# Decoder layer on one core: a quarter of the regrouping transfers issued by ScalarE, keys dealt in runs of 32

**Trace summary.** How to read it: one execution, slowest core, us unless ns; L and a number is a source line. 1 busy time by engine, 2 the same in 40 slices (tenths; PEclk the granted TensorE clock), 3 DMA queues, 4 the chain that set the end, 5 groups by cost and what they waited for, 6 DMA issues and landing times.

```text
span 1606.9 us, 23677 instructions
## 1 busy us (share of the span) xinstructions
PE 1397.2 (87%) x6662; PEld 1147.4 (71%) x6663; DVE 992.7 (62%) x1631; ACT 670.6 (42%) x1426; POOL 611.2 (38%) x513
## 2 busy tenths in 40 slices
PE   4877888898988888989889957898999999999996
PEld 4755766676766666767666735677899888888995
DVE  5635867777868777778687846765633322332554
ACT  2324545454545454545454533443323443543221
POOL 0003444444544444545444674102270332241332
PEclk9998999999999999999999988998999999999998
DMA  4336676767676767676766440003252344343453
GB/s 160 133 112 196 170 202 169 205 177 198 185 202 174 210 162 211 173 204 182 195 175 188 115 112 14 1 1 121 87 214 83 126 139 168 135 143 115 146 161 104
DMA packets 135967, 239.76 MB, mean 149 GB/s; under 512 B 33041, under 2 KB 61713, under 8 KB 130162
## 3 DMA queue, kind: packets, MB, share of 16 engines
q1 hardware_dynamic: 116194, 138.93, 31.3%
q10 hardware_dynamic: 9648, 57.68, 11.0%
q0 software_dynamic: 10080, 42.61, 7.7%
HBM read 120.49 MB, written 43.12 MB: 102 GB/s over the span
## 4 chain that ended last, share of the span: by engine, by line
SPq 43%; PE 24%; DMA 10%; issue 8%; DVE 7%; ACT 4%; POOL 2%; ACTq 0%; DVEq 0%; POOLq 0%
SPq L566 36%; PE bank L294 7%; PE bank L296 6%; PE bank L295 6%; DMA picked<-sorted_rows,choice_row 4%; DMA rows<-sorted_rows 3%; DMA regroup<-probs 2%; SPq L578 2%; SPq L570 2%; SPq L576 1%; PE bank L1526 1%; DVE block_t L1041 1%; DVE xnT L984 1%; POOL picked L743 1%; DVE xn L969 1%
## 5 line engine op out<-in xcount | busy, mean ns | idle before, releaser
L657 POOL TENSOR_TENSOR pT<-block_t,pT 128x512 fp32r<-128x512 f32 x256 | 328.1, 1289 | 380.3 <-ACT pT L753 380.3
L1041 DVE STREAM_TRANSPOSE block_t<-regroup 128x512 f32<-128x512 f32 x256 | 280.9, 1097 | 122.1 <-DMA regroup<-probs 119.9
L806 ACT ACTIVATE probs<-bank,negmax 128x512 f32<-128x512 f32 x256 | 176.3, 689 | 424.8 <-DVE negmax L1053 246.6
L294 PE MATMUL bank<-ew,xT 128*128 128x352 f32 (+1 forms) x544 | 182.2, 335 | 2.0 <-DVE xT L984 1.8
L1053 DVE TENSOR_REDUCE negmax<-bank 128x1 f32<-128x512 f32 x256 | 173.5, 678 | 14.1 <-PE bank L296 13.8
L296 PE MATMUL bank<-ew,xT 128*128 128x352 f32 (+1 forms) x544 | 176.3, 324 | 0.0
L295 PE MATMUL bank<-ew,xT 128*128 128x352 f32 (+1 forms) x544 | 176.0, 324 | 0.0
L294 PE MATMUL bank<-ckvT,qT 128*128 128x512 f32 x256 | 110.8, 433 | 65.0 <-ACT probs L806 50.0
L753 ACT ACTIVATE pT<-block_t 128x512 fp32r<-128x512 f32 x256 | 158.4, 620 | 3.8 <-PE bank L296 2.9
L702 POOL TENSOR_TENSOR ew<-ew_raw,ew 128x1408 f32 (+5 forms) x29 | 65.4, 2278 | 191.5 <-ACT ew L753 191.4
L294 PE MATMUL bank<-pT,ckv 128*128 128x512 f32 x256 | 112.8, 441 | 18.4 <-POOL pT L657 18.4
(11 more groups left out here) (198 smaller groups left out, 3083.8 us busy)
## 6 DMA issues: line engine op xcount, KB each, us to landing
regroup<-probs SPq DMA_DIRECT2D x1024, 64.0 KB, 2.0
cqT<-cq_latents ACTq DMA_DIRECT2D x30, 1536.0 KB, 8.2
inv_row<-inverse_sums SPq DMA_DIRECT2D x64, 256.0 KB, 3.4
sorted_rows<-zero_rows SPq DMA_DIRECT2D x56, 256.0 KB, 3.7
ew_raw<-gate_up_w POOLq DMA_DIRECT2D x10, 1408.0 KB, 6.0
rows<-sorted_rows SPq DMA_DIRECT2D x36, 256.0 KB
sorted_rows<-y_out ACTq DMA_DIRECT2D x36, 256.0 KB, 2.0
rows<-xn SPq DMA_DIRECT2D x32, 256.0 KB
```

The source lines that it names most:

```text
L294: pe.matmul(acc, lhs[1], rhs[0], start=first, stop=False)
L657: pool.tensor_tensor(pT[:, 1, j, :], block_t[:, j], f32(pT[:, 0, j, :]), ALU.subtract).then_inc(pt_low, 1)
L806: act.activation(probs[:, (u + 1) % 2, :, s, :], bank[s % 2][:].rearrange("p (a k) -> p a k", a=G), ACT.Exp, bias=negmax[:, n % 8:n % 8 + ...
L1041: dve.transpose(block_t[:, j].rearrange("p (b r) -> p b r", r=32), regroup[:, w % 2].rearrange("p g t (k j) -> p (g t) j k", j=QT)[:, :, j ...
```

**Timings so far.**

| what | value |
|---|---|
| median of 3 runs (lowest, highest) | 1616.56 us (1609.32, 1616.56) |
| the profiled execution | 1608.49 us, span 1606.9 us, mean granted clock 0.963 |
| busy in the span: TensorE, VectorE, ScalarE, GpSimd | 1397.2, 992.7, 670.6, 611.2 us |
| share of the chain that ended last: SyncE's queue; its L566 (regrouping issues) | 43%; 36% |
| block transposes (L1041, VectorE) | 256, 1097 ns each |
| regrouping transfers (L566) | 1024 of 64 KB, 2.0 us from issue to landing |
| zero-fill transfers (L578) | 56 of 256 KB, 3.7 us from issue to landing |
| latent loads on ScalarE's queue | 30 of 1536 KB, 8.2 us from issue to landing |

**Task.**

```python
def reference(x, ctx_1024, ...):
    x = x + attn(layernorm(x), ...)       # the part that the change touches
    x = x + xattn(layernorm(x), ctx_1024, ...)
    x = x + ffn(layernorm(x), ...)        # top-2 of 8 experts, and shared experts
    return x

def attn(hidden, ...):                    # b = 4, s = 512, H = 16, D = 128
    c_kv = hidden @ W_DKV.T + b           # 128 wide
    k = (c_kv @ W_UK.T + b).reshape(b, s, H, D)
    v = (c_kv @ W_UV.T + b).reshape(b, s, H, D)
    c_q = hidden @ W_DQ.T + b             # 384 wide
    q = (c_q @ W_UQ.T + b).reshape(b, s, H, D)
    probs = softmax(einsum("bqhd,bkhd->bhqk", q, k) / sqrt(D))
    attn = einsum("bhqk,bkhd->bqhd", probs, v).reshape(b, s, H * D)
    return attn @ W_O.T + b
```

**Patch.** Of the 16 regrouping transfers of a unit, the four with d = 0 (source and target in the same partitions) are issued by ScalarE, between the first and the second exponential of an iteration; SyncE issues the other twelve. Keys are dealt to blocks as `(j k)`, so that a transpose reads runs of 32 contiguous elements; to match, GpSimd copies the key latents into a new buffer `keys` in dealt order, two copies per batch entry, and TensorE turns them from there. The 56 zero-fill transfers move out of the units into the loop of latent spills, 14 per batch entry.

```diff
--- before.py
+++ after.py
@@ -117,6 +117,7 @@
         projb = sb("projb", [P, 1 + KQ], F32, early)
         xnT1 = sb("xnT1", [P, 2, 2, KD, S], F32R, early)
         xn1 = sb("xn1", [P, QT, D], F32, early)
+        keys = sb("keys", [P, 2, S], F32, early)
         early.close()
 
 
@@ -214,6 +215,7 @@
         ob_ready = sem("ob_ready")
         obias_added = sem("obias_added")
         turned = sem("turned")
+        keys_dealt = sem("keys_dealt")
         turned_high = sem("turned_high")
         turned_low = sem("turned_low")
 
@@ -462,6 +464,10 @@
                 before.get(u, none)()
                 iteration(u, 0)
 
+        def move_quarter(eng, slot, g, a):
+
+            eng.dma_start(regroup[32 * a:32 * a + 32, slot, g], probs[32 * g:32 * g + 32, slot, a]).then_inc(regrouped[slot], 16)
+
         def pv_bank(v):
 
             return bank[5 if v % 2 else 3]
@@ -540,6 +546,7 @@
             for b in ORDER[1:]:
                 load_x(b)
 
+            sp.wait_ge(zero_ready, 1)
             sp.wait_ge(ob_zero, 1)
             sp.dma_start(ob_sum[0:1, :], o_b).then_inc(ob_loaded, 16)
             sp.wait_ge(fold_split, 2)
@@ -548,22 +555,22 @@
             for b in range(B):
                 sp.wait_ge(proj_split, proj_no["latent", b, KQ])
                 sp.dma_start(cq_dram[ORDER[b]], f32(cqT[:, b % 2])).then_inc(cq_spilled[b % 2], 16)
+                for i in range(FILL * (LAPS - 1) // B * b, FILL * (LAPS - 1) // B * (b + 1)):
+                    sp.dma_start(sorted_dram[i * P:(i + 1) * P, :].rearrange("p (k c) -> p k c", k=KD),
+                                 zero_rows[:].unsqueeze(1).to_broadcast([P, KD, P])).then_inc(zeroed, 16)
                 if b == 1:
                     sp.wait_ge(fold_split, 4)
                     load_head("M", 2)
                     load_head("N", 2)
-            sp.wait_ge(zero_ready, 1)
-
             def iteration(u, lap):
                 if has(u):
                     slot = u % 2
                     sp.wait_ge(exp_done, QT * (u + 1) + lap * (QT * LAP))
                     sp.sem_inc(regrouping, 1)
                     hold(sp, blocks_turned, QT * (u - 1) + lap * (QT * LAP))
-                    for d in range(G):
+                    for d in range(1, G):
                         for g in range(G):
-                            a = (g + d) % G
-                            sp.dma_start(regroup[32 * a:32 * a + 32, slot, g], probs[32 * g:32 * g + 32, slot, a]).then_inc(regrouped[slot], 16)
+                            move_quarter(sp, slot, g, (g + d) % G)
                     sp.wait_ge(rowinv_ready, u + 1 + lap * LAP)
                     sp.sem_inc(inv_storing, 1)
                     hold(sp, inv_loaded[slot], 16 * (u // 2) + lap * (16 * LAP // 2))
@@ -575,8 +582,6 @@
                     hold(sp, mix_scaled, u - 2 + lap * LAP)
                     sp.dma_start(inv_row[:, slot], inv_dram[slot].unsqueeze(0).to_broadcast([P, S])).then_inc(inv_loaded[slot], 16)
                 if 0 <= u < UNITS - LAP:
-                    sp.dma_start(sorted_dram[bass.ds((u + lap * LAP) * P, P), :].rearrange("p (k c) -> p k c", k=KD),
-                                 zero_rows[:].unsqueeze(1).to_broadcast([P, KD, P])).then_inc(zeroed, 16)
                     if u and u % LAP == 0:
                         for kind, f in (("M", u - 2), ("N", u - 1)):
                             sp.wait_ge(att_split, split_no("F", f, lap))
@@ -645,9 +650,16 @@
             pool.wait_ge(ident_zero, 1)
             pool.affine_select(out=ident[:], in_=ident[:], compare_op=ALU.not_equal, fill=1.0, base=0,
                                pattern=[[-1, P]], channel_multiplier=1).then_inc(ident_ready, 1)
+            inverse_std()
             for b in range(B):
-                inverse_std()
-
+                if b + 1 < B:
+                    inverse_std()
+                pool.wait_ge(proj_split, proj_no["latent", b, 0])
+                hold(pool, turned, 2 * b)
+                for part in range(2):
+                    pool.tensor_copy(keys[:, part].rearrange("p (j a k) -> p a j k", j=QT, a=G),
+                                     f32(ckvT[:, part, ORDER[b] * S:(ORDER[b] + 1) * S]).rearrange("p (a j k) -> p a j k", j=QT, a=G)
+                                     ).then_inc(keys_dealt, 1)
 
             def iteration(u, lap):
                 x, v, w = u - 3, u - 2, u - 1
@@ -807,6 +819,11 @@
                                        bias=negmax[:, n % 8:n % 8 + 1], accum_out=rowsum[:, n % 8:n % 8 + 1]).then_inc(exp_done, 1)
                     if s == 0 and has(v):
                         block_high(v, 3)
+                    if s == 0 and has(u):
+                        act.wait_ge(exp_done, QT * (u + 1) + tiles)
+                        hold(act, blocks_turned, QT * (u - 1) + tiles)
+                        for g in range(G):
+                            move_quarter(act, u % 2, g, g)
                     if s == 1 and has(x):
                         act.wait_ge(mix_scaled, x + 1 + lap * LAP)
                         hold(act, out_ready, QT * (x // 2 - 1) + lap * (QT * LAP // 2))
@@ -1039,7 +1056,7 @@
                         dve.wait_ge(regrouped[w % 2], 16 * G * G * (w // 2 + 1) + lap * (16 * G * G * LAP // 2))
                     hold(dve, pt_low, QT * (w - 1) + j + 1 + tiles if w else 0)
                     dve.transpose(block_t[:, j].rearrange("p (b r) -> p b r", r=32),
-                                  regroup[:, w % 2].rearrange("p g t (k j) -> p (g t) j k", j=QT)[:, :, j, :]).then_inc(blocks_turned, 1)
+                                  regroup[:, w % 2].rearrange("p g t (j k) -> p (g t) j k", j=QT)[:, :, j, :]).then_inc(blocks_turned, 1)
 
                 for s in range(QT):
                     n = QT * (u + 1) + s
@@ -1345,7 +1362,7 @@
                 op.then_inc(proj_product, 1)
 
             def turn(b):
-                pe.wait_ge(proj_split, proj_no["latent", b, 0])
+                pe.wait_ge(keys_dealt, 2 * b + 2)
                 if b < 2:
                     pe.wait_ge(fold_split, 2 * b + 2)
                 if b:
@@ -1353,8 +1370,7 @@
                     pe.wait_ge(turned_low, b)
                 for part in range(2):
                     for t in range(QT):
-                        keys = ckvT[:, part, ORDER[b] * S:(ORDER[b] + 1) * S].rearrange("p (k j) -> p j k", j=QT)[:, t]
-                        op = pe.transpose(bank[6 + part][:, t * P:(t + 1) * P], f32(keys), ident[:])
+                        op = pe.transpose(bank[6 + part][:, t * P:(t + 1) * P], keys[:, part, t * P:(t + 1) * P], ident[:])
                     op.then_inc(turned, 1)
 
             def fold_first(j):
```

**Forecast.** SyncE's issue chain was taken to pace attention, with TensorE and its fold waits the bound after the change. About 80 us saved over 64 units, against about 10 us lost once, gave 1545 us, range 1515 to 1585.

**Effect.** Faster: a run takes 3.5% less time than it did.

| | before | after |
|---|---|---|
| median of 4 runs (lowest, highest) | 1613.43 us (1609.32, 1616.56) | 1556.47 us (1553.56, 1559.88) |
| ratio to before, 95% interval | | 0.9649 (0.9614 to 0.9684) |
| span of the profiled execution | 1606.9 us | 1554.9 us |
| first regrouping issue to the issue that follows the last one | 107.1 to 942.2 us, 835.1 us | 108.4 to 882.2 us, 773.8 us |
| from there to the end of the span | 664.7 us | 672.7 us |

The kernel is 57 us faster by the medians. In the two traces the attention stage is 61.3 us shorter, it starts 1.3 us later, and the rest of the kernel is 8.0 us longer.

A forecast was written before the change was run, and what follows sets the result against it.

The forecast's parts named there:

- The zero fill and the smaller chain: SyncE's queue in attention: losing four issues (2.6 us) and the zero fill (0.64 us) leaves about 10 us per unit.
- The length of a unit: Attention stage: TensorE and its waits for weight folds become the bound, estimated at 11.8 us per unit.
- the forecast 80 us: Attention stage: 64 units times 1.3 us saved each, about 80 us less.
- its rival: ScalarE's queue: four issues wait behind the 1.5 MB latent load and delay units; about 1645 us, chance of slower 0.05.
- ScalarE takes the four issues without harm: ScalarE in attention: four issues add 2.6 us, making 9.0 us, where it already idles for the row maximum.
- The rival in which these issues delay every unit: Attention: four issues delay the second exponential; a unit takes 13.6 us, the kernel about 1645 us; chance of slower 0.05.
- The contiguous transposes: VectorE in attention: transposes of 1.1 us each may get shorter, which the sum doesn't need.
- The start: Before attention: 56 zero-fill transfers squeezed between the latent spills cost about 10 us once.
- the range: Whole kernel: predicted time between 1515 and 1585 us, around 1545 us.
- the sum: Whole kernel: 1610 to 1616 us less 70 us gives 1545 us.

**Why the prediction was right, and which of its terms were off.**

**The main cause: SyncE's chain of issues is no longer the longest thing in a unit.** My forecast was that attention is paced by SyncE's queue, whose 16 issues of about 0.64 us and small issues fill the 13.1 us of a unit (one head of one batch entry), and that taking four of them away makes TensorE the bound. So it came in the main: the attention stage went from 835.1 to 773.8 us, SyncE's share of the chain fell from 43% to 9%, and SyncE, which waited 3.9 us in the stage before, now waits 153.7 us for exponentials. The cause was tried from both sides. With the queue move alone the kernel took 1561.9 us, 54 us under the time before; with all of the change but the queue move it took 1590.6 us, 23 us under it. The parts don't add up (54 and 23 against 57), since both shorten the same chain, and once it is below TensorE's time, shortening it further earns little. That TensorE is the bound after the change is so for most of the time and not all of it: 45 us more TensorE work in the stage made the changed kernel 29 us slower.

The Trainium skill, "DMA: Bandwidth & Descriptors", section "Rules for kernel authors", says that spreading transfers over several issuing engines brings no bandwidth and only saves the sequencer's issue time. The trace agrees: a regrouping transfer lands a median 2.1 us after its issue from either queue, 2.0 us before, and the gain is issue time.

**The zero fill and the smaller chain.** The forecast counted 2.6 us less for the four issues and 0.64 us for the zero fill, a SyncE chain of about 10 us against TensorE's 11.8 us. Batches now follow each other after 10.0 to 10.5 us where nothing else holds them, so the sizes held. That the rest of the chain is not needed below TensorE's time held too: with the zero fill and the old key order left in place the kernel took 1561.9 us (1557.3 to 1569.5), 2 to 5 us behind the full change.

**The length of a unit: 12.15 us, not 11.8 us (the term that was too small).** The 64 units earned 61 us instead of the forecast 80 us. 63 steps from one unit's regrouping issues to the next took 773.8 less 7.9 us, or 12.15 us each. The forecast took TensorE's 11.4 busy us per unit and added 0.4 us for waits, the same for every unit. TensorE's busy time came out lower, at 11.0 us per unit (702.2 us in the stage), so what was too small is the term for waits.

Units are not alike. Of every eight, four carry a weight fold: TensorE multiplies two weight matrices of a later head, and its next product waits for the result. The table has SyncE's steps added up over four units (us, mean of five laps of eight units from the 18th batch of issues on):

| kernel | four units without a fold | four units with one |
|---|---|---|
| before | 51.8 | 53.6 |
| the change | 45.7 | 53.3 |
| the change, all 16 issues on SyncE | 48.3 | 54.0 |
| the change, three of four fold waits dropped | 46.8 | 48.7 |
| the change, latent load of 128 KB instead of 1536 KB | 41.8 | 53.7 |

Nearly the whole gain lies in the units without a fold, which fell from 12.9 to 11.4 us each, below the 11.8 us forecast. Those with a fold went from 13.4 to 13.3 us. Two things were missing in the forecast:

- Waits for weight folds. TensorE stands still 2.1 us for each value fold and up to 1.9 us for each of the others, 34 us in the 500 us from 250 to 750 us, 0.83 us per unit. They stood in the trace of the kernel before with nearly the same total (36.1 us in the same stretch, the last two of the lines below, which are its waits from 250 to 750 us before: total us, times, longest us) and had only to be added. With three of four of these waits dropped the kernel took 1525.1 us, 32 us less.

```profile
PE bank L294 <- ACT probs L806: 24.9, 15, 2.8
PE bank L294 <- DVE n_sb L984: 21.4, 10, 2.1
PE bank L294 <- DVE m_sb L984: 14.7, 10, 1.9
```

- Regrouping transfers that land late. A 1536 KB latent load, every second unit, starts beside the last regrouping issues; the last of these then lands after 7.06 us instead of 2.1 us, and that unit, if it has no fold, takes 12.5 us instead of 10.4 us. With the load cut to 128 KB the kernel took 1528.8 us, 28 us less. Before, the late landings were there as well (7.4 us at most). The forecast had no term for them: its rival put the load in front of ScalarE's own four issues, and the time was lost where it runs beside SyncE's.

**Average against maximum.** The forecast compared averages, 10 us for SyncE with 11.8 us for TensorE. But units differ: in the changed kernel those without a fold take 10.1 to 10.4 us, or 12.5 to 12.7 us beside a load, and those with a fold 12.3 to 15.3 us. With all issues on SyncE those without a fold take 11.9 to 12.2 us each, as SyncE's chain is longer than what they need, and those with a fold stay nearly as they were; what the first lose, the others can't give back. By averages that kernel should have taken about 1575 us, and it took 1590.6 us.

**ScalarE takes the four issues without harm.** They take 2.4 us (0.53 and 1.91 us in its queue) between the first and the second exponential. From 250 to 750 us its wait for the row maximum rose from 148.9 to 201.9 us, so it idles more there than before, not less, and TensorE's waits for exponentials in these 500 us fell from 24.9 to 3.9 us. With the four issues on ScalarE, four units with a fold take 53.3 us, and 54.0 us with all issues on SyncE. The rival in which these issues delay every unit did not come.

**The contiguous transposes.** Forecast as not needed, and so they are for nearly all of the gain: 1097 ns became 700 ns, 101 us of VectorE time in all, and with the old key order the kernel took 1567.2 us (1556.7 to 1571.9), 10 us more by the medians; the attention stage in its trace is 5.6 us longer. The Trainium skill, "SBUF — State Buffer", section "Door 1: The DMA port swizzle", says that SBUF has 16-byte cachelines, that full bandwidth needs at least two accesses to a line, and that a stride is free up to 4 fp32 elements. This read strides by exactly 16 bytes, one element per line. The measurement agrees with the need for two accesses and differs from the figure of 4 elements: this stride isn't free for this instruction.

**The start: 10 us forecast, 1.3 us measured.** The 56 zero fills between the latent spills keep the DMA engines fully busy (a share of 1.01 at 318 GB/s from 50 to 100 us, 0.27 before), but the spill on which attention waits landed in 6.75 instead of 5.04 us. The first regrouping issue came at 108.4 instead of 107.1 us. What the forecast had not looked at is the queue: 14 zero-fill issues in a row took 15.9 us there, 1.1 us each, against 0.64 us each among the units before. The last spill was still issued at once, 0.1 us after its data was ready.

**The rest of the kernel: nothing forecast, 8.0 us lost.** From the last regrouping issue of attention to the first activation of the experts it is 187.8 us instead of 181.5 us. The same place in the kernel before and after (window, length, PE, PEld, DVE, ACT, POOL, granted clock, DMA share, GB/s):

```profile
967.20:992.20 25.00, 16.15 (x71) 11.79 (x70) 15.34 (x32) 10.47 (x20) 12.06 (x9) 0.93 0.06 22
```

```profile
907.20:932.20 25.00, 17.11 (x63) 12.68 (x61) 13.44 (x29) 9.64 (x19) 11.30 (x9) 0.80 0.06 20
```

TensorE's granted clock averages 0.80 in the stretch after, where it was 0.93, and fewer matmuls (63 for 71) take more time. It doesn't follow from the change: the changed kernel with the old key order has 182.9 us there, with all issues on SyncE 182.2 us, and the kernel before with the queue move alone 187.8 us. Why one execution falls into it and another not stays open.

So the range held, and the sum was 13 us too good by the medians (70 us forecast, 57 us measured). In the traces attention is 19 us and the rest of the kernel 8 us short of the forecast, and the start is 9 us better than feared, 18 us in all; the other 5 us are the difference between the medians and the profiled executions, which are 52 us apart.

**What to carry to other kernels.**

When a queue's issues fill a stage back to back, count its issues as you would an engine's busy time, and move some to another engine's queue; the gain ends where the next chain begins, so work out that chain with its waits, not with busy time alone. Compare chains unit by unit, since a pipeline takes the longer one in each unit and averages hide this: here the units that carried extra work gained next to nothing. After such a fix look at what the freed transfers now meet: a large load issued beside the last small ones held them up by 5 us.

**What the runs showed of the hardware.**

- An issue of a 64 KB transfer costs a queue about 0.63 us in a row (16 in 10.0 to 10.5 us on SyncE, 4 in 2.4 us on ScalarE), and more in some batches during which a latent load starts (16 in up to 11.7 us); it lands a median 2.0 to 2.1 us after its issue.
- An issue cost more where the DMA engines were full: 256 KB zero fills took SyncE's queue 1.1 us each where the DMA share was 1.01, and 0.64 us where it was 0.67 to 0.70.
- Small transfers from SyncE's queue land in 7.06 us instead of 2.1 us beside a 1536 KB transfer from ScalarE's queue: separate queues don't shield them from each other.
- A 32x32 block transpose of 128x512 fp32 takes 1097 ns reading every fourth element and 700 ns reading runs of 32.
- After an idle spell of 2.1 us at a fold (the wait in front of 504.25 us in the kernel before), TensorE's matmuls started 0.43 us apart instead of 0.23 us for some 3 us: the granted clock was 0.52 from 504.8 to 507.8 us, which is the lower of its two levels (1.2 GHz), and 1.00 from 508 to 511 us, the higher (2.4 GHz). Of the ten value-fold waits of that length from 250 to 750 us, three were followed by such a stretch and seven were not. From the trace of the kernel before (start us, us, matmul, idle before it):

```profile
504.25 0.79 PE L294 MATMUL bank<-cqT,m_sb 128*128 128x512 f32 x1 [2.14 <-DVE n_sb L984]
504.84 0.63 PE L295 MATMUL bank<-cqT,m_sb 128*128 128x512 f32 x1
505.27 0.63 PE L296 MATMUL bank<-cqT,m_sb 128*128 128x512 f32 x1
...
507.99 0.39 PE L294 MATMUL bank<-ckvT,qT 128*128 128x512 f32 x1
508.22 0.40 PE L295 MATMUL bank<-ckvT,qT 128*128 128x512 f32 x1
```
